# Two cross-attention layers: exponentials with key sums on ScalarE, two banks for the gram products, ip weights placed by transfers

### What does this kernel compute?

```python
scores_t = einsum('bhsd,bhtd->bhst', q, k_t) * attn_scale
probs_t = softmax(scores_t)                       # 73 text keys
text_out = einsum('bhst,bhtd->bhsd', probs_t, v_t)
attn_scores = einsum('bhsd,bhnd->bhsn', q, k_ip) * attn_scale
qsem = l2norm(einsum('bhst,bte->bhse', probs_t, text_ehs))
sem = einsum('bhse,bne->bhsn', qsem, l2norm(ip_ehs))
probs_ip = softmax(attn_scores + 0.5 * sem) * spatial_mask[None, None, :, None]
ip_out = einsum('bhsn,bhnd->bhsd', probs_ip, v_ip)
out = (text_out + ip_out) @ W_out + b_out + hidden
```

### Which lines change?

In the second layer VectorE only takes the negated maximum; ScalarE reads the score banks eight times per pair of tiles, with the maximum as its bias, and writes exponentials and key sums. The scale is multiplied into the second layer's keys beforehand. The two gram products of a slot go to two banks (one of them shared with the transposes). Their sums over the keys are one reduction per group, placed after the maximum, and the inverse square root is a power on GpSimd in place of three Newton steps. The ip weights are transposed by VectorE in 32x32 blocks and put into 4 rows of pT by four transfers, and the values product of the second layer comes one slot later (lag 8 in place of 7). Some buffers, orders and waits follow from that.

```diff
-    PV_LAG = (6, 7)
+    PV_LAG = (6, 8)
+        g_bank = [t_ps[:, 0, 0:NT * WIN].rearrange("p (t l) -> p t l", t=NT), g_ps[:]]
...
+        def place_ip(sp, m, par, g, layer):
+            sp.wait_ge(pipT_done, G * (m - B) + g + 1)
+            rows = pT[(par * G + g) % 2][WIN:WIN_IP].rearrange("p h (t q r) -> p (h t) q r", t=NT, r=BLK)
+            for q in range(P // BLK):
+                sp.dma_start(rows[:, :, q, :], pipT[q * BLK:q * BLK + N_IP]).then_inc(ip_in, 16)
...
+        def ip_logits(pool, m, par, g, layer):          # replaces refine_norm
+            ...
+            nc.gpsimd.tensor_tensor(rnorm[:], norm2[:], neg_half[:], ALU.pow).then_inc(rnorm_done, 1)
+            ...
+            nc.gpsimd.tensor_tensor(dot[:], dot[:], rnorm[:].unsqueeze(2).to_broadcast([P, HT, N_IP]), ALU.mult).then_inc(sem_done, 1)
+            ...
+            nc.gpsimd.tensor_tensor(logit[:], att[:, g].rearrange("p h t n -> p (h t) n"), dot[:], ALU.add).then_inc(logit_done, 1)
... ScalarE, in each slot
+                    if u := norm_unit(*a):
+                        copy_dot(*u)
+                    if v := ip_unit(*a):
+                        act.wait_ge(ip_step, 5 * (G * (m - B) + g) + 2)
+                        nc.scalar.activation(logit[:], logit[:], ACT.Exp).then_inc(ip_exp, 1)
...
                         act.wait_ge(t_ready, 10 * m + i + 1)
+                        if layer == 1 and hp == 0 and not (isinstance(m, int) and m == B and g < 2):
+                            act.wait_ge(pv_ready, G * m + g - 1)
                         buf = pT[(mp * G + g) % 2]
                         nc.scalar.activation(buf[0:WIN, 2 * hp:2 * hp + 2, :], t_ps[0:WIN], ACT.Copy).then_inc(t_copied, 1)
-                    if ipu:
-                        act.wait_ge(it_ready, G * (ipu[0] - B) + ipu[2] + 1)
-                        nc.scalar.activation(pT[(ipu[1] * G + ipu[2]) % 2][WIN:WIN_IP], ...
+                    if (u := pv_unit(*a)) and u[3] == 1:
+                        evac_o(*u)
...
+            def exponentials(m, i):
+                g, tp = divmod(i, 2)
+                act.wait_ge(max_done, 10 * m + i + 1)
+                nc.scalar.activation(att[:, g].rearrange("p h t n -> p t h n")[:, 2 * tp:2 * tp + 2],
+                                     s_ps[:, :, 0:GL].rearrange("p b (h l) -> p b h l", l=L)[:, :, :, L_TEXT:L],
+                                     ACT.Copy).then_inc(att_done, 1)
+                act.wait_ge(rden_done, 10 * m + i)
+                for b in range(2):
+                    for h in range(HG):
+                        k = b * HG + h
+                        ex = nc.scalar.activation(e_v[g][:, 2 * tp + b, h, 0:L_TEXT], s_ps[:, b, h * L:h * L + L_TEXT], ACT.Exp,
+                                                  bias=row_max[:, k:k + 1], accum_out=den[:, 0, k:k + 1])
+                ex.then_inc(exp_done, 1)
... VectorE, in each slot
+                    if u := ip_unit(*a):
+                        ip_back(*u)
                     if u := of(*a, lag=5, count=2 * G, layers=(1,)):
-                        context_norm(*u, 1)
+                        context_product(*u, 1)
                     if su:
                         softmax_front(*su)
+                    if u := norm_unit(*a):
+                        context_norm(*u)
...
                     if u := of(*a, lag=4, count=2 * G, layers=(1,)):
-                        context_norm(*u, 0)
+                        context_product(*u, 0)
... TensorE
                 if layer == 1 and not first(m - B, i):
-                    pe.wait_ge(att_done, c - 10 * B)
+                    pe.wait_ge(exp_done, c)
...
+                    if early_scores:
+                        scores(*su)
                     if tu:
                         transposes(*tu)
+                    if pu and pu[3] == 1:
+                        values_product(*pu)
...
-                    if ipu:
-                        transpose_ip(*ipu)
```

More of the change, by code:

```diff
@@ L536, in attention_block @@
         gm = sb("gm", [P, WIN])
[L537 to L548, removed]
+        HT = HG * NT
+        prod = sb("prod", [P, HT, L])
+        norm2 = sb("norm2", [P, HT])
+        rnorm = sb("rnorm", [P, HT])
+        neg_half = sb("neg_half", [P, HT])
+        att = sb("att", [P, G, HG, NT, N_IP])
+        dot = sb("dot", [P, HT, N_IP])
+        logit = sb("logit", [P, HT, N_IP])
+        ip_max = sb("ip_max", [P, HT])
+        ip_den = sb("ip_den", [P, HT])
+        pip = sb("pip", [P, HT * N_IP + BLK - N_IP])
+        pipT = sb("pipT", [P, HT, BLK])
         e = sb("e", [P, G, E_ROW])
@@ L628, in norm_unit, with ip_unit, outputs_of @@
             return of(*a, lag=6, count=G, stride=2, layers=(1,))
+        def ip_unit(*a):
+            return of(*a, lag=7, count=G, stride=2, layers=(1,))
+        def outputs_of(slot, prev, has_cur):
+            if not has_cur:
+                return range(KC) if slot == G + 1 else ()
+            if prev == 0:
+                return [slot - G] if slot >= G else []
+            return {6: [0, 1], 7: [2], 8: [3], 9: [4]}.get(slot, [])
         def first(m, i=0):
@@ L700, in load_values @@
             if layer == 1:
[L701 to L705, removed]
+                sp.dma_start(val[WIN:WIN_IP, :], values_ip.rearrange("(b n) c -> b n c", n=N_IP)[b]).then_inc(valip_in, 16)
+        def place_ip(sp, m, par, g, layer):
[3 more added lines that the diff above has]
+                sp.dma_start(rows[:, :, q, :], pipT[q * BLK:q * BLK + N_IP]).then_inc(ip_in, 16)
         def values_count(m, layer):
@@ L777, in half @@
                         sp.dma_start(tail_res[c], xs[prev][n - 1 - B * prev, c]).then_inc(tail_in, 16)
+                    for slot in range(SLOTS):
+                        if ip := ip_unit(n, par, cur, prev, slot):
+                            place_ip(sp, *ip)
                     for c in range(KC):
@@ L798, in half @@
                         load_keys(sp, n + 1, g, nxt)
-                    if slot == 5 and has_prev and has_cur:
+                    if slot == 5 + (prev or 0) and has_prev and has_cur:
                         sp.wait_ge(pv_ready, G * n)
@@ L902, in half, with copy_dot @@
                         split_x_hi(n + 1, slot - G, 1 - par)
[L903 to L915, removed]
+            def exponentials(m, i):
[11 more added lines that the diff above has]
+                ex.then_inc(exp_done, 1)
+            def copy_dot(m, mp, g, layer):
+                q = G * (m - B) + g
+                act.wait_ge(prod_done, HG * q + HG)
+                if not first(m - B, g):
+                    act.wait_ge(logit_done, q)
+                nc.scalar.activation(dot[:], prod[:, :, L_TEXT:L], ACT.Copy).then_inc(dot_done, 1)
             def evac_o(m, mp, g, layer):
@@ new lines, in context_product, with context_norm @@
+                dve.wait_ge(g_ready, HG * q + h + 1)
+                if h == 0 and not first(m - B, g):
+                    dve.wait_ge(norm_done, 2 * q)
+                    dve.wait_ge(dot_done, q)
+                nc.vector.tensor_tensor(prod[:, h * NT:(h + 1) * NT, :], g_bank[hh][:, :, 0:L], e_v[g][:, :, h, :],
+                                        ALU.mult).then_inc(prod_done, 1)
+            def context_norm(m, mp, g, layer):
+                q = G * (m - B) + g
+                dve.wait_ge(prod_done, HG * q + HG)
+                if not first(m - B, g):
+                    dve.wait_ge(rnorm_done, q)
+                nc.vector.tensor_reduce(norm2[:], prod[:, :, 0:L_TEXT], AX.X, ALU.add).then_inc(norm_done, 1)
+                dve.wait_ge(norm_done, 2 * q + 1)
+                nc.vector.tensor_scalar(norm2[:], norm2[:], EPS * EPS, None, ALU.max).then_inc(norm_done, 1)
@@ L1031, in half @@
+                nc.vector.transpose(pipT[:], pip_blocks).then_inc(pipT_done, 1)
             def half(n, par, cur, prev, nxt):
@@ L1076, in half, with add_residual @@
-                    if v := norm_unit(*a):
-                        ip_back(*v)
+                    if has_prev:
+                        for c in outputs_of(slot, prev, has_cur):
+                            add_residual(n - 1, 1 - par, c, prev, has_cur)
+            def add_residual(m, mp, c, layer, has_cur):
+                ring = (mp * G + c) % 2
+                dve.wait_ge(op_ready, G * m + c + 1)
+                if has_cur:
+                    bank, residual, y_to = proj_ps[(G + c) % 2][:], res[ring][:], outs[ring][:]
+                    dve.wait_ge(res_in[ring], ring_count(m, mp, c))
+                    if not (isinstance(m, int) and m == 0 and c < 2):
+                        dve.wait_ge(out_done[ring], ring_count(m, mp, c) - 16)
+                else:
+                    bank, residual, y_to = tail_banks[c], tail_res[c], tail_outs[c]
+                    dve.wait_ge(tail_in, 16 * KC)
+                if isinstance(m, int) and m == 0 and c == 0:
+                    dve.wait_ge(small_in, 16 * 3)
```

(94 more changed lines are left out.)

278 lines of the change are left out of this document (86 added, 192 removed).

### What did one profiled run look like?

How to read it: one execution, slowest core, us unless ns; L and a number is a source line. 1 busy time by engine, 2 the same in 40 slices (tenths; PEclk the granted TensorE clock), 3 DMA queues, 4 the chain that set the end, 5 groups by cost and what they waited for, 6 DMA issues and landing times.

```text
span 1350.8 us, 24479 instructions
## 1 busy us (share of the span) xinstructions
PE 1269.6 (94%) x7925; PEld 1049.0 (78%) x7925; DVE 909.4 (67%) x1853; ACT 589.9 (44%) x980; POOL 442.1 (33%) x912
## 2 busy tenths in 40 slices
PE   7999988999999999999999899898998989989987
PEld 7999976777777777777877777787776877778764
DVE  3435456666666666666787787777877778788773
ACT  3324415444444444444444344454444444445442
POOL 1201014323232332423343434434434344344331
PEclk9999999999999999999999999999999999999999
DMA  8568721222131322334250211212112022020121
GB/s 262 175 250 257 284 66 53 68 86 91 53 109 42 110 83 60 103 99 142 76 156 22 82 37 44 77 39 69 49 42 78 23 66 68 28 84 19 47 71 40
DMA packets 93021, 121.80 MB, mean 90 GB/s; under 512 B 33323, under 2 KB 56859, under 8 KB 92639
## 3 DMA queue, kind: packets, MB, share of 16 engines
q1 hardware_dynamic: 88127, 98.24, 23.2%
q0 software_dynamic: 4768, 22.02, 4.9%
HBM read 82.95 MB, written 37.26 MB: 89 GB/s over the span
## 4 chain that ended last, share of the span: by engine, by line
PE 41%; issue 22%; POOL 16%; DVE 5%; ACT 1%; POOLq 1%; DVEq 0%; ACTq 0%
PE a_proj_ps L1184 23%; PE a_s_ps L1098 6%; PE a_t_ps L1118 6%; POOL a_e L728 4%; PE a_o_ps L1161 4%; POOL x_hl L720 3%; POOL a_yx L743 2%; POOL a_dot L752 2%; POOL a_y L747 2%; POOL a_yx L741 2%; POOL a_yx L745 2%; PE a_g_ps L1134 1%; DVE a_fused L1003 1%; PE a_o_ps L1143 1%; DVE a_prod L975 1%
## 5 line engine op out<-in xcount | busy, mean ns | idle before, releaser
L728 POOL TENSOR_TENSOR a_e<-a_e,a_den 128x616 f32<-128x616 f32 (+1 forms) x160 | 191.4, 1197 | 611.1 <-DVE a_den L958 611.1
L1184 PE MATMUL a_proj_ps<-x_hl,wq_hl 128*128 128x512 f32 x1200 | 308.9, 399 | 3.2 <-PEq L118 3.2
L1184 PE MATMUL a_proj_ps<-a_o_hl,wo_hl 128*128 128x512 f32 x1155 | 301.3, 400 | 4.1 <-DVE a_o_hl L931 4.1
L1184 PEld LDWEIGHTS a_proj_ps<-x_hl,wq_hl 128*128 128x128 f32 x1200 | 217.6, 189 | 53.2 <-issue 15.2
L1184 PEld LDWEIGHTS a_proj_ps<-a_o_hl,wo_hl 128*128 128x128 f32 x1155 | 207.5, 189 | 54.4 <-issue 13.4
L875 ACT ACTIVATE a_pT<-a_t_ps 96x1024 f32<-96x1024 f32 x160 | 162.9, 1018 | 103.1 <-PE a_t_ps L1118 103.0
L949 DVE TENSOR_REDUCE a_den<-a_e 128x8 f32<-128x616 f32 (+1 forms) x160 | 124.5, 778 | 116.3 <-ACT a_e L893 116.3
L1134 PEld LDWEIGHTS a_g_ps<-a_gm,a_pT 96*128 96x128 f32 x1280 | 166.2, 191 | 24.7 <-DVE a_prod L975 9.6
L941 DVE TENSOR_REDUCE a_row_max<-a_s_ps 128x8 f32<-128x616 f32 (+1 forms) x160 | 124.7, 779 | 88.3 <-PE a_s_ps L1098 88.3
L1098 PE MATMUL a_s_ps<-a_key_bd,a_q_hl 128*128 128x308 f32 x960 | 176.8, 320 | 4.0 <-DVE a_q_hl L1057 3.6
L1118 PEld LDWEIGHTS a_t_ps<-a_ident,a_e 128*96 128x96 f32 x1280 | 141.9, 129 | 47.7 <-issue 36.2
(11 more groups left out here) (100 smaller groups left out, 1223.8 us busy)
## 6 DMA issues: line engine op xcount, KB each, us to landing
a_res<-xT SPq DMA_DIRECT2D x40, 256.0 KB, 3.0
x1T<-a_outs SPq DMA_DIRECT2D x40, 256.0 KB, 3.1
a_xraw<-x1T SPq DMA_DIRECT2D x40, 256.0 KB, 2.7
a_xraw<-xT SPq DMA_DIRECT2D x35, 256.0 KB, 2.8
a_res<-x1T SPq DMA_DIRECT2D x35, 256.0 KB, 2.8
outT<-a_outs SPq DMA_DIRECT2D x35, 256.0 KB, 3.0
keys<-kst SPq DMA_DIRECT2D x20, 308.0 KB, 7.8
a_key_bd<-keys SPq DMA_DIRECT2D x320, 19.2 KB, 2.1
```

The lines of the kernel that those rows point to most:

```text
L728: nc.gpsimd.tensor_tensor(v, v, r.unsqueeze(3).to_broadcast([P, 2, HG, keys_of(layer)]), ALU.mult).then_inc(prob_done, 1)
L1184: mm = nc.tensor.matmul(bank, w[:, a, k, c * P:(c + 1) * P], rhs[:, b, k, :], start=(k == 0 and a == b == 0), stop=(k == k_of - 1 and a == 1))
```

### How fast was the old version?

| what | value |
|---|---|
| time, median of 3 runs | 1354.96 us (1353.63 to 1358.44) |
| the profiled execution: time / span | 1352.72 / 1350.8 us |
| PE busy | 1269.6 us (94%) |
| DVE busy | 909.4 us (67%) |
| ACT busy | 589.9 us (44%) |
| POOL busy | 442.1 us (33%) |
| copy of pT on ScalarE (L875) | x160, 1018 ns each |
| copy of the ip scores on ScalarE (L890) | x65 from 750 to 1330 us, 198 ns each |
| the one power on GpSimd (L232, context block, 128x32) | 5471 ns |

### Did it help?

New time over old: 0.9576, so faster.

The kernel after takes 1299.11 us (median of 4 runs, 1297.02 to 1299.83) against 1356.53 us before in the same comparison: ratio 0.9576, interval [0.9553, 0.9599]. The forecast was 1305 us, range 1283 to 1335. In the profiled executions 1352.72 us became 1299.39 us, and the span went from 1350.8 to 1297.6 us.

What follows compares the result with a forecast made beforehand. The prediction took TensorE to bound the kernel: 1355 us, less 69.5 for the ip-weight transposes and the wait before them over 40 units, plus 14 for the exponentials' loop and 5 for the tail, about 1305 us, range 1283 to 1335.

Steps and rivals of the forecast that it cites:

- TensorE sets the pace.: Where the change acts, TensorE was taken as limiting: busy 379.88 of 380 us in the first layer, 532.01 of 580 in the second.
- The wait before the transposes leaves, 36.9 us in 580.: Second layer: TensorE's 36.9 us idle before the ip-weight transposes, waiting for VectorE's chain ip_front, exponential, ip_back, was to vanish.
- The transposes are worth 22.2 us in 580, 26 in the layer.: Second layer: moving the ip-weight transposes off TensorE was to remove their 22.2 us of its time in the 580 us stretch.
- VectorE's saving lies off the path.: Second layer: VectorE sheds subtraction, key sums, most fused additions and seed, but at 449.87 of 580 us busy this gains no time.
- The exponentials on ScalarE are 2.2 to 2.8 us a pair and cost 14 us by a loop.: Second layer: eight exponentials replace one of 689 ns; next scores wait for them, charged 0.25 to 0.4 us per slot pair.
- The tail costs 5 us.: End of the kernel: a tail one slot later was charged 5 us.
- the loop: Every second slot: scores, transposes, values product, pT copy, o evacuation, ip scores, exponentials; 7.3 to 7.9 us plus 0.4 of hand-overs.
- The strongest counter-case: Running sum doubles each exponential to about 0.55 us; loop slots take 10 and 8.2 us, kernel near 1395 us; slower 0.09.

### Why the prediction came true in its number, and which step failed

The main cause of the measured outcome: TensorE, whose work sets the pace of the second layer, no longer waits for the ip weights (45.6 us) or transposes them, and the other engines' chains in each slot have become short enough that new waits took back only about a third of it. Both halves are needed. With the move of the ip weights alone (with its later slot, the new order on TensorE and the second bank for the gram products) the kernel took 1375.2 us, where the kernel before took 1353.4 us beside it. With all the relief of VectorE but not the move it took 1358.9 us, where the kernel before took 1356.2 us. Both together took 1299.1 us. Whether the new order and the second bank are needed for it was not tested apart from the move.

- **"TensorE sets the pace."** Right. It was busy 92.2% of a 540 us stretch of the second layer and is now 96.5%; the first layer, at 380 of 380 us, did not move. By the Trainium skill (Perfetto Trace Analysis, section Identifying the Most-Contended Engine) one first finds the most contended engine, but matmul busy time is not a good measure of TensorE's distance from its limit. The runs here bear the warning out: transposes of 24.5 us put back lengthened the kernel by 12 to 15 us.
- **"The wait before the transposes leaves, 36.9 us in 580."** Right for this wait: 33.3 us between 740 and 1280 us before and 45.6 us in the whole kernel (the forecast's 36.9 us come to 43 by 40 groups for 34), none after. The largest wait left in that stretch is 5.7 us. But that it left is the work of the move, with the slot put between; with a relieved VectorE and the old slot it stayed at 33.6 us.
- **"The transposes are worth 22.2 us in 580, 26 in the layer."** Too large by the direct measurement: put back without anything waiting for them, transposes of 24.5 us cost 12 to 15 us. In the execution that lost 15 us TensorE's busy time rose by 19.1 us, as part of them overlaps its neighbours, and its idle time fell by 3.8 us. Between the kernels before and after TensorE's busy time fell by 23.1 us, nearer the forecast; so the two ways of pricing the term differ, 12 to 15 us against 23.
- **"VectorE's saving lies off the path."** This is the step that failed. It was read from a busy share of 449.87 in 580 us, and a share does not show an in-order chain. With only the exponentials and key sums put back on VectorE the kernel took 1320.1 us, 21 us more. With its per-head reductions and four fused additions back as well it took 1347.2 us, and with the seed and GpSimd's Newton steps too 1375.2 us. In that last kernel the fused additions, a maximum and a subtraction stood ahead of the low half of the queries, and TensorE waited up to 3.5 us for it, of which VectorE had itself waited 2.0 us for GpSimd. ScalarE, whose exponential of the ip logits stands ahead of its copy of the transposed probabilities, waited for VectorE's subtraction 124.1 us of 540 there, 86.6 us with only the exponentials and key sums back, and 42.3 us in the kernel after. So the last 28 us are not VectorE's alone. The saving is not a gain of its own (alone with the exponentials moved the old kernel took 1366.2 us, 13 us more than before); it is what lets the other gain through. The new order puts the scores first in TensorE's slot, right behind the low half of the queries; what it costs by itself was not measured.
- **"The exponentials on ScalarE are 2.2 to 2.8 us a pair and cost 14 us by a loop."** The size was right: eight starts about 0.30 us apart, 2.4 us. The charge was not: in the slot looked at they were through at 1070.35 us and the next scores began at 1071.49 us, and TensorE waited for exponentials only 1.2 us of 540. The move also takes from ScalarE a copy of the ip rows of 1873 ns per group, which the forecast did not count: with this copy still there the same eight exponentials made the old kernel 13 us slower.
- **"The tail costs 5 us."** It cost 3: from the last gram product to the end 24.9 us after, 21.9 before.

The sum came to 50 us of gain, and 57 were measured (53 between the two profiled executions). These 53 us are 23.1 us less busy time of TensorE and 30.1 us less idle time; the forecast had 26 us less of the one and, with 43 us of wait gone and 19 us charged for loop and tail, 24 us less of the other. That it came close is partly luck. TensorE's idle time outside the wait for the ip weights did rise, by 15.5 us (35.6 to 51.1), near the 19 us charged, but not by the loop for which 14 us were charged: it is spread over waits for the copy of the transposed probabilities (5.7 us between 740 and 1280 us), for the gram matrix (4.0), for the low half of the outputs (4.1, 2.2 before) and smaller ones. The forecast gave the four new transfers no price. In the traces SyncE, which issues in program order, stood ready for the gram matrix in the kernel before (it waited 84.9 us of 540 for TensorE's last gram product of a sequence), and with the new transfers it issued the matrix late (in the kernel with the move alone once 5.8 us after that product ended, with a TensorE wait of 2.3 us). No run took this apart. The strongest counter-case, that the sums double each exponential to 0.55 us, did not occur: a read of the sum shows 224 ns, but the next exponential starts before it is done. (Its own terms, 18.2 us for two slots in place of 17.1, give nearer 1400 us than its 1395.)

### What carries over to other kernels?

When an engine works in program order, read what stands ahead of each hand-over in its slot, not its busy share: at 78% busy (449.87 of 580 us) VectorE looked free, and putting its work back cost 21 us, or 48 with the work per group. Moving a result one pipeline slot later takes away the wait for it only if the same engines also have room to make everything that is now wanted earlier, so price such parts together; measured one by one, one half here lost 22 us and the other 3. An idle TensorE stretch can cost twice, once as the wait and once by the clock after it: with the move alone TensorE was idle 46.8 us longer than in the kernel after and took 25.9 us more for the same 7765 matmuls. And look what stands behind new transfers in the same queue: here it is the gram matrix, for which TensorE waited 4.0 us of 540 in the kernel after.

### What did the runs show of the hardware that was not expected?

**A VectorE operation held for as long as one of GpSimd.** The subtraction of the ip maximum, 128x64, takes 225 ns at its shortest and 1215 ns as a median in the kernel after. The timeline shows what runs beside it:

```profile
1062.36 1.17 POOL L743 TENSOR_TENSOR a_e<-a_e,a_den 128x584 f32<-128x584 f32 x1 [0.27 <-DVE a_den L980]
1062.39 1.22 DVE L1010 TENSOR_TENSOR a_logit<-a_logit,a_ip_max 128x64 f32<-128x64 f32 x1
```

GpSimd's product of probabilities started 0.03 us earlier, and the subtraction ended 0.08 us after it, five times as long as alone. The Trainium skill (SBUF — State Buffer, section Who interferes with whom) says that a VectorE instruction with two SBUF inputs contends with a GpSimd instruction that reads SBUF, calls this contention an exclusive lock, and says that issue order decides who blocks. The trace agrees: the subtraction reads two tiles of SBUF, and in the kernel with the move alone, where GpSimd is usually not at that product then, its median is 225 ns. About 1 us for each of 40 groups sits in VectorE's chain in this way. Of TensorE's waits behind it, that for the low half of the queries was 1.4 us of 540 and that for the copy of pT, which on ScalarE comes behind this subtraction, 5.7 us; how much of them is due to it was not tested.

**The power on GpSimd goes by its size.** 128x32 took 5471 ns and 128x16 takes 2911 ns, while GpSimd's products of 128x16 in the kernel with the move alone take 0.21 to 0.22 us each. Even so one power in place of twelve Newton operations was the shorter chain: from its start to the finished ip logits 3.8 us (1058.25 to 1062.09 us) in the kernel after, and from the first Newton operation to the scaled dot products 4.4 us (1074.74 to 1079.14 us) in the kernel with the move alone.

**The clock after a wait.** In the kernel with the move alone, after a TensorE wait of 3.5 us, the granted clock was 0.66 over the next 5 us, and eight gram products that take 1.03 us elsewhere took 1.81 us. The Trainium skill (TensorE: Matmul & The Clock Gate, section HAM oscillation — how this bites in real kernels) tells of the same pattern, a wait for data that sends the array back to its lower clock, so that the next work starts slow; the trace agrees, except that the first microsecond after the wait was still at 1.00 and the fall to 0.50 came behind it.
